# Down products one slot earlier, and a reordered tail, in a Strassen-like gated MLP stack

## What was changed

Each `down` moves one slot ahead: the first tile of a step goes into the last slot of the same step, the others follow, and three are left behind the loop (four before). The low part of the down weights is made earlier on ScalarE and GpSimd. `take`, which adds the accumulators to x, stands one place earlier on VectorE. ScalarE rounds two operands of the last group one step earlier. In the last step all four output transposes stand ahead of the c12 sum, the gates follow each other, and the closing transposes of TensorE go by halves; ScalarE issues the stores of its own output tiles.

```diff
@@ sync: stores of the last rows
             for c in range(CH):
-                for n in range(2):
-                    sp.wait_ge(out_ok[n], c + 1)
-                    t0 = c * TC + 2 * n
-                    sp.dma_start(out_t[:, 1, t0:t0 + 2, :], x_nat[:, 0, t0:t0 + 2, :]).then_inc(stored, 16)
+                sp.wait_ge(out_ok[1], c + 1)
+                t0 = c * TC + 2
+                sp.dma_start(out_t[:, 1, t0:t0 + 2, :], x_nat[:, 0, t0:t0 + 2, :]).then_inc(stored, 16)
@@ gpsimd: weights(n)
                 low_a22(n)
+                low_a1(n, 1)
+                if n:
+                    low_dn(n - 1)
                 low_s(n, 0)
-                low_a1(n, 1)
                 low_s(n, 1)
@@ gpsimd: loop
-                low_dn(n)
+                if n == NSB - 1:
+                    low_dn(n)
@@ scalar: loop
                     high_h(n - 1, 2)
-                    if n == FIRST[3] - 1:
-                        high_t(3, B11)
-                        high_t(3, B21)
                     high_h(n - 1, 3)
...
-                if n + 1 < NSB:
-                    high_s(n + 1, 0)
                 nonlinear(n, 1)
                 if n + 1 < NSB:
                     high_a1(n + 1, 1)
                 nonlinear(n, 2)
+                if n + 1 < NSB:
+                    high_s(n + 1, 0)
+                high_dn(n)
 
                 copy_u2(2 * n + 1)
...
                     high_s(n + 1, 1)
-                high_dn(n)
...
+                if n == FIRST[2]:
+                    for i in (B11, B21):
+                        high_t(3, i)
@@ scalar: output
                                      out_bank(c, 0)[:, :], ACT.Copy).then_inc(out_ok[0], 1)
+                act.wait_ge(out_ok[0], c + 1)
+                act.dma_start(out_t[:, 1, c * TC:c * TC + 2, :], x_nat[:, 0, c * TC:c * TC + 2, :]
+                              ).then_inc(stored, 16)
@@ tensor: out_transposes(c)
-                pe.wait_ge(acc_out, 4 * 3 + 2 * c + 2)
-                for n in range(2):
-                    for i in range(2):
-                        t0 = T + (c * TC + 2 * n + i) * P
-                        for m in range(KD):
+                for m in range(KD):
+                    pe.wait_ge(acc_out, 4 * 3 + 2 * c + m + 1)
+                    for n in range(2):
+                        for i in range(2):
+                            t0 = T + (c * TC + 2 * n + i) * P
                             mm = nc.tensor.transpose(...)
-                    mm.then_inc(out_tp[n], 1)
+                        if m == KD - 1:
+                            mm.then_inc(out_tp[n], 1)
@@ tensor: loop
                     m2(j)
-                    down(n - 1, 2 * a)
+                    if j == 2:
+                        down(0, 0)
+                    down(n - 1, 2 * a + 1)
                     m7(j)
                     m5(j)
                     if j + 1 < 2 * NSB:
                         m1(j + 1)
-                    down(n - 1, 2 * a + 1)
+                    if a == 0:
+                        down(n - 1, 2)
+                    else:
+                        down(n, 0)
                     m4(j)
                     m3(j)
-            for i in range(4):
+            for i in range(1, 4):
                 down(NSB - 1, i)
@@ vector: loop
                 if n == NSB - 1:
-                    for m in range(KD):
-                        out_turn(0, m)
+                    for c in range(CH):
+                        for m in range(KD):
+                            out_turn(c, m)
+                for g in range(3):
+                    if n == FIRST[g + 1]:
+                        take(g, 0)
                 add_c12(2 * n)
                 gate(n, 0)
...
                 gate(n, 1)
                 for g in range(3):
                     if n == FIRST[g + 1]:
-                        take(g, 0)
+                        take(g, 1)
                 if n == FIRST[3] - 1:
                     low_t(3, T2)
+                if n == NSB - 1:
+                    gate(n, 2)
                 low_h(n, 1)
...
-                gate(n, 2)
-                for g in range(3):
-                    if n == FIRST[g + 1]:
-                        take(g, 1)
-                if n == NSB - 1:
-                    for m in range(KD):
-                        out_turn(1, m)
+                if n < NSB - 1:
+                    gate(n, 2)
...
             add_c12(2 * NSB - 1)
+            gate(NSB - 1, 3)
             low_h(NSB - 1, 2)
-            gate(NSB - 1, 3)
             low_h(NSB - 1, 3)
```

## The program it belongs to

```python
# x: (2, 1024, 256); cond_8: (2, 8); all float32
x = x + L0(x)            # linear + LoRA
x = x + L1(x)            # conditioned, masked linear
# L2: two of eight experts for each batch row, and a shared MLP
def _gemma_mlp(x, gate_w, up_w, down_w):      # 256 -> 1024 -> 256
    g, u = x @ gate_w, x @ up_w
    return (gelu(g) * u) @ down_w
x = x + sum_e(w[b, e] * _gemma_mlp(x, expert e)) + _gemma_mlp(x, shared)
# L3: one expert of eight for each batch row    # 256 -> 512 -> 256
hidden = silu(x @ wu.T + bu) * (x @ wg.T + bg)
x = x + hidden @ wd.T + bd
```

## Baseline

| what | value |
|---|---|
| time, median of 3 runs | 481.48 us (481.38 to 483.0) |
| the profiled execution's own time; its span | 481.52 us; 479.6 us |
| TensorE matmul busy | 459.8 us (96%) |
| VectorE, ScalarE, GpSimd busy | 377.5, 321.4, 310.2 us (79%, 67%, 65%) |
| `down` matmuls, L793 and L796 (busy by modelled ends, which overlap) | 87.5 + 87.4 + 69.5 us |
| low part of the down weights, GpSimd L408 | 28 of 1731 ns mean |

### Profiler output for the unedited kernel

One profiled execution on the slowest core, in us unless ns is written; L12 is line 12 of the kernel. 1 busy time (PEld: TensorE's weight loads), 2 busy tenths in 40 slices (PEclk: granted clock), 3 DMA queues, 4 the chain that ended last, 5 costly groups with the idle time before them and its releaser, 6 DMA issues.

```text
span 479.6 us, 6388 instructions
## 1 busy us (share of the span) xinstructions
PE 459.8 (96%) x2056; PEld 376.2 (78%) x2056; DVE 377.5 (79%) x465; ACT 321.4 (67%) x622; POOL 310.2 (65%) x294
## 2 busy tenths in 40 slices
PE   4899999999999999999999999999999999988994
PEld 4687888887888888888888788888888888866783
DVE  2897776998888786667878988886778788797776
ACT  5448666777777766777666686776766778775651
POOL 0167766696776867668576777767867667669410
PEclk9999999999999999999999999999999999998999
DMA  6950012055130662204003030040300000000025
GB/s 149 357 174 2 0 43 90 0 157 94 21 126 0 159 95 47 97 1 133 0 22 111 2 131 2 1 131 1 131 1 0 2 1 1 0 0 2 0 44 133
DMA packets 58641, 29.54 MB, mean 62 GB/s; under 512 B 40560, under 2 KB 52464, under 8 KB 58608
## 3 DMA queue, kind: packets, MB, share of 16 engines
q1 hardware_dynamic: 58608, 29.13, 22.3%
HBM read 27.02 MB, written 2.10 MB: 61 GB/s over the span
## 4 chain that ended last, share of the span: by engine, by line
PE 59%; DVE 10%; POOL 3%; ACT 3%; issue 3%; DVEq 0%
PE bank L793 14%; PE bank L727 13%; PE bank L733 12%; PE bank L729 12%; PE bank L796 7%; DVE g_f L1007 2%; DVE g_f L1002 2%; DVE t_lo L965 1%; DVE h_lo L1014 1%; POOL t_lo L413 1%; ACT h_hi L545 1%; DVE u_f L973 1%; DVE x_f L1025 1%; DVE u_f L980 1%; DVE g_f L980 1%
## 5 line engine op out<-in xcount | busy, mean ns | idle before, releaser
L727 PE MATMUL bank<-t_hi,gu_hi 128*128 128x512 f32 x392 | 154.5, 394 | 2.3 <-DVE g_f L980 1.7
L733 PE MATMUL bank<-t_lo,gu_hi 128*128 128x512 f32 x392 | 153.3, 391 | 3.3 <-POOL t_lo L413 1.8
L729 PE MATMUL bank<-t_hi,gu_lo 128*128 128x512 f32 x392 | 153.1, 391 | 0.0
L1014 DVE TENSOR_TENSOR h_lo<-g_f,h_hi 128x512 fp32r<-128x512 f32 x112 | 105.0, 938 | 37.5 <-ACT h_hi L545 37.4
L403 POOL TENSOR_TENSOR gu_lo<-s_f,gu_hi 128x512 fp32r<-128x512 f32 x56 | 77.3, 1380 | 85.4 <-ACT gu_hi L500 85.4
L545 ACT ACTIVATE h_hi<-g_f 128x512 fp32r<-128x512 f32 x112 | 70.5, 630 | 58.0 <-DVE g_f L1002 46.5
L727 PEld LDWEIGHTS bank<-t_hi,gu_hi 128*128 128x128 f32 x392 | 73.9, 189 | 21.9 <-DVE g_f L980 3.5
L733 PEld LDWEIGHTS bank<-t_lo,gu_hi 128*128 128x128 f32 x392 | 73.9, 188 | 20.1 <-DVE t_lo L965 2.5
L793 PE MATMUL bank<-h_hi,dn_lo 128*128 128x512 f32 x224 | 87.5, 391 | 1.8 <-DVE h_lo L1014 1.8
L793 PE MATMUL bank<-h_hi,dn_hi 128*128 128x512 f32 x224 | 87.4, 390 | 0.0
L729 PEld LDWEIGHTS bank<-t_hi,gu_lo 128*128 128x128 f32 x392 | 73.9, 189 | 14.8
(11 more groups left out here) (108 smaller groups left out, 595.9 us busy)
## 6 DMA issues: line engine op xcount, KB each, us to landing
raw_gu<-n_L_cond_skill_gate_dram SPq DMA_DIRECT2D x8, 512.0 KB, 3.9
raw_gu<-in_L_cond_skill_up_dram SPq DMA_DIRECT2D x8, 512.0 KB, 5.4
raw_dn<-n_L_cond_skill_down_dram SPq DMA_DIRECT2D x8, 512.0 KB, 6.2
l_nat<-in_L_cond_weight_dram SPq DMA_DIRECT2D x4, 512.0 KB, 5.8
x_nat<-in_x_dram SPq DMA_DIRECT2D x4, 512.0 KB, 9.6
raw_gu<-_L_cond_shared_gate_dram SPq DMA_DIRECT2D x4, 512.0 KB, 5.4
raw_gu<-in_L_cond_shared_up_dram SPq DMA_DIRECT2D x4, 512.0 KB, 6.4
raw_dn<-_L_cond_shared_down_dram SPq DMA_DIRECT2D x4, 512.0 KB, 7.2
```

Of the source, the lines that this page charges most:

```text
L727: nc.tensor.matmul(bank[:, :], gu_hi[:, n % 2, a, w, :], t_hi[b][:, t, :], start=start, stop=False, skip_group_check=True)
L729: nc.tensor.matmul(bank[:, :], gu_lo[:, n % 2, a, w, :], t_hi[b][:, t, :], start=False, stop=False, skip_group_check=True)
L733: nc.tensor.matmul(bank[:, :], gu_hi[:, n % 2, a, w, :], t_lo[b][:, t, :], start=False, stop=True, skip_group_check=True).then_inc(made, 1)
L1014: nc.vector.tensor_tensor(h_lo[:, t, :], g_f[:, t, :], h_hi[:, t, :].bitcast(F32), ALU.subtract).then_inc(hlo_ok, 1)
```

## Forecast, written ahead of the run

The prediction took TensorE to bound the loop, so that only its idle time could be won. Gains of 4 us against losses of 3 us gave 1 us faster, 480.5 us, with a range of 477.2 to 484.2.

## Measured

Change in run time: -1.4%.

The changed kernel takes 474.73 us (median of 4 runs, 474.45 to 479.42) beside 482.24 us of the kernel before (4 runs, 481.38 to 484.97). The ratio is 0.986, with an interval of 0.9815 to 0.9905: 1.4% faster, by some 7 us. The forecast was 480.5 us, and its range ended at 477.2.

The account below looks back on a forecast made before the run.

Parts of the forecast that it names:

- The bound: Whole loop: TensorE sets the time, a matmul every 0.227 us; its named waits, few us, are all that can be won.
- Regular steps: Loop steps without operand making: the tightest tile's low part ends 0.2 us before its earlier slot, so no cost.
- Eight operand steps: Steps where VectorE also makes the next group's operands: first tile's low part about 0.45 us late, 8 x 0.4 = 3 us lost.
- The wait for GpSimd at the last group's start: TensorE waits 1.8 us for a low part queued behind the down weights' low part, which now runs earlier: 1.5 us gained.
- The clock behind it: Clock dip following the wait at the last group's start: may shrink, gaining another 1 us.
- The c12 sum: One of TensorE's three waits on this sum (1.7 us together) gains 0.5 us, as ScalarE's rounding moves one step ahead.
- The tail: Behind the loop: 1.8 us of low-part waits fall by about 0.5; transposes by halves and second store queue give 0.5 more.
- The rival that was named: Regular steps: ScalarE's two extra roundings use up the slack, 24 steps lose 0.2 us each, about 485 us; slower had chance 0.24.

## Afterwards

### Why the forecast was wrong, and by which step

The main cause of the gain is the new order of the weight split on ScalarE and GpSimd: the high and low parts of the down weights are made earlier, those of the Strassen sums later. By itself this took the kernel from 481.72 to 476.20 us (ratio 0.9882), 5.5 of some 7 us. The earlier slots, which the title names, changed the time from the first `down` to the end by 0.1 us when they alone were put back (418.9 against 419.0 us, in one trace of each; the medians of four runs, 474.73 and 476.55 us, scatter too much to tell). The rest came with the tail's order and the last group's operands. They were not run apart, but the traces place them: from the kernel with the new split and the slots to the changed one, 1.1 us went behind the loop's last product, where only the tail's order differs (13.5 to 12.4 us), and 0.6 us at one wait ahead of the last group, where only the operands differ (0.74 to 0.16 us).

- **The bound.** Said: TensorE sets the loop, and only its waits can be won. Right: in both traces the matmuls of a regular step follow each other at 0.227 us. Behind the first `down`, TensorE's named waits fell from 7.1 to 2.6 us, and a stretch of low clock that cost about 1.4 us went: 5.9 of the 6.7 us by which the two traces differ there.
- **Regular steps cost nothing, with 0.2 us to spare on a step's third tile.** The outcome is right, the margin wrong: that tile's low part came 1.12 us ahead of its slot, because it and a gate ahead of it had become 0.5 us shorter each. The first tile's margin fell instead, from 1.1 to 0.4 us, because its low part had become longer (0.69 to 1.38 us).
- **Eight operand steps lose 0.4 us each, 3 us in all.** This step failed, and it is the largest single error. It compared the new slot with the time at which the old trace had the first tile's low part ready (0.45 us late), and so took VectorE's old times as fixed. But the same change moved GpSimd's passes, and the old times had these passes in them. Measured: the low part was ready 0.36 us ahead of its slot, and no wait for it stands in any of the steps in which operands of the second and third group are made, so the forecast loss of 3 us did not come. As a reading of the old trace the sum was near: against the earlier slots its first tile is 0.03 to 0.48 us late in eight steps, 2.4 us in all. The mechanism itself is real: with only the sums put back in their old place in the changed kernel, waits of 0.26 to 0.29 us for just this tile appeared in four such steps, and the matmul behind each started about 0.4 us late, which is the loss that was forecast for a step.
- **The wait for GpSimd at the last group's start, 1.5 us gained.** Right: 1.84 us fell to 0.19, and to 0.18 with the new split alone. The queue shows why: the pass for the down weights (1.73 us) no longer stands ahead of the operand's.
- **The clock behind it, perhaps 1 us.** Right in kind, somewhat small in size: over 436 to 442 us the granted clock was 0.73 of full speed before, with matmuls at the 1.2 GHz level for some 3 us, and 1.00 after. Seven matmuls started 0.43 us apart in place of 0.227, which is about 1.4 us.
- **The c12 sum (VectorE adds block products, TensorE's m5 waits for it), 0.5 us of one wait.** This term was mis-sized, and its reason held for one place only: all three waits (1.7 us) went. The two in the first groups went with the earlier down weights alone. The late pass held up GpSimd, so that its four passes for the next step's sums fell beside VectorE's gate and low part (1.25 and 1.23 us; 0.75 and 0.68 without them). VectorE was then too late for the c12 sum by 0.59 us. My first account blamed the pair of operand low parts that follows; the run with the down weights alone kept that pair at 2.93 us and lost the named wait. The third, ahead of the last group, was put down to ScalarE's rounding. With the rounding a step ahead but the old slots it was still 0.43 us of 0.54, so it went with the slots. With the slots but the rounding in its old place, TensorE waited 0.74 us for the first tile's low part there instead, and with both 0.16 us: the rounding earned its 0.6 us as the slots' partner.
- **The tail, 1 us (shorter waits, transposes by halves, a second store queue).** Mis-sized: 0.6 us. From the loop's last product to the end, 14.4 us became 12.4, of which 1.36 is the `down` that moved into the loop. Up to VectorE's last copy the tail gained 1.2 us beyond that. But from that copy to the end, while the last stores land, the time rose from 2.8 to 3.4 us, so the second store queue shows no gain; why the stores end later stays open. With the old slots put back the tail is 2.0 us shorter than before, of which 0.8 came already with the new split alone.
- **What was not foreseen.** The earlier slots cover the 1.09 us for which TensorE waited for VectorE's low part at the last group's start, but in that group's first step the earlier slot meets a low part that isn't ready: 1.13 us in the changed kernel, 1.11 in the one with the new split and the slots. That is one reason why the slots come out even. And the two pieces of the split need each other: sums later brought 0.6 us by themselves (at the edge of the noise), down weights earlier 1.9, both 5.5. Alone, the earlier down weights leave ScalarE waiting 2.79 us for GpSimd's sums in the last group, ahead of a copy that TensorE needs (2.16 us).
- **The rival that was named** (regular steps lose 0.2 us each through ScalarE's two extra roundings, 485 us) did not come: from the first `down` to 425 us TensorE shows no named wait.

Summed: gains of 4 us were forecast and about 7 came; losses of 3 us were forecast, and those that came are 1.3 us of waits (1.13 and 0.16), in places that weren't named.

On the collisions, the Trainium skill says, on the page "SBUF — State Buffer" in the section "Who interferes with whom", that a VectorE instruction with two SBUF inputs contends with a GpSimd instruction that reads SBUF, and one with at most one SBUF input doesn't, outside the two-port modes. The traces agree: the gate with both tensors in SBUF went from a mean of 1395 ns to 1159, and the gate with one factor in a PSUM bank stayed at 737 and 740. The low part of the hidden tiles, with both inputs in SBUF, changed too, but the other way (938 to 1021): the new order moved some collisions there and removed others.

### What to carry to other kernels

When a change moves work on two engines that collide, the durations in the old trace belong to the old neighbours: ask what each pass takes alone and what will run beside it, before an old finishing time is set against a new deadline. A pass on a helper engine that nobody waits for can still be the cause of a wait, through the passes queued behind it and through what those then run beside. Try the pieces of such a reordering together as well as alone: here neither told the worth of the pair.

### What the runs showed of the hardware that was not expected

VectorE's and GpSimd's passes were mostly longer where they ran side by side. In the changed kernel a low part of 128x512 took 0.68 us alone and up to 1.78 beside a GpSimd pass; GpSimd's 128x512 subtraction took 1.29 us or 1.74. The down weights' low part went from a mean of 1731 to 1298 ns only by standing elsewhere. Two waits of TensorE of 1.09 and 1.84 us, close together, were followed by a granted clock of 0.73; with the same two places at 1.07 and 0.18 us, in the kernel with the new split alone, it stayed at 1.00. It also stayed at 1.00 over the 6 us around a single wait of 2.16 us (440 to 446 us, in the kernel with the down weights earlier alone).
